# Scattering the rows of a 32-expert layer by place, with the experts taken from the last down

### What does this kernel compute?

```python
def _moe_core(x, gate_w, w13, w2):          # x 1024 x 256, I = 128, E = 32, K = 4
    T = x.shape[0]
    N = T * K
    C = 2 * N // E                           # 256 seats
    scores = jax.nn.softmax(jnp.einsum('th,eh->te', x, gate_w), axis=-1)
    topk_w, topk_ids = jax.lax.top_k(scores, K)
    topk_w = topk_w / jnp.sum(topk_w, axis=-1, keepdims=True)
    flat_ids, flat_w = topk_ids.reshape(-1), topk_w.reshape(-1)
    order = jnp.argsort(flat_ids)
    sorted_eid, tok = flat_ids[order], order // K
    counts = jnp.zeros((E,), jnp.int32).at[flat_ids].add(1)
    starts = jnp.cumsum(counts) - counts
    pos = jnp.arange(N) - starts[sorted_eid]
    buf = jnp.zeros((E, C, 256), x.dtype).at[sorted_eid, pos].set(x[tok], mode='drop')
    g, u = jnp.split(jnp.einsum('ech,ehf->ecf', buf, w13), 2, axis=-1)
    eo = jnp.einsum('eci,eih->ech', jax.nn.silu(g) * u, w2)
    out_slots = eo[sorted_eid, pos]
    return jnp.zeros_like(x).at[tok].add(out_slots * flat_w[order][:, None])
```

### Which lines change?

The scatter runs by places: first the highest seat of every tile's tokens, then the second, and so on, with a semaphore for each place. The experts are taken from the last (31) down. A token that goes to expert 31 has it as its highest seat, so the rows of the last expert are whole after the first place, those of expert 30 after the second, of 29 after the third and of 28 after the fourth; SyncE waits for the place that an expert needs before it loads the rows. The first three experts (`EARLY`) run one at a time, without the software pipeline; the other 29 run in the pipeline as before. The turning of the table without a seat and the copy of it go between the products of the first expert, and the 32 diagonals are made in two halves behind the first and the second expert.

```diff
--- before.py
+++ after.py
@@ -327,6 +327,7 @@
         ZERO_FIRST = 7
         KEY_BANKS = (0, 1, 2, 3, 0, 1, 4, 5, 6, 7, 4, 5, 6, 7, 4, 6)
         KEY_GROUPS = (6, 12, 16)
+        EARLY = TOP1 - 1
         G = (2, 2, F2 // P, F3 // P)
         TURNS = [(NT[L] - G[L]) // G[L] for L in range(4)]
 
@@ -410,6 +411,10 @@
 
         def halves(L):
             return 2 * tiles(L)
+
+        def expert_at(k):
+
+            return E1 - 1 - k
 
         EXPERT = 2 * (NT0 + NT1)
         HALVES = EXPERT + E1
@@ -547,20 +552,24 @@
                     sp.wait_ge(sem("wd_lo"), tiles(2))
                 else:
                     sp.wait_ge(sem("ew_lo"), k - 3)
-                sp.dma_start(e_w[k % 4], a["w1"][k]).then_inc(sem("slot_in", k % 4), 16)
+                sp.dma_start(e_w[k % 4], a["w1"][expert_at(k)]).then_inc(sem("slot_in", k % 4), 16)
 
             def expert_rows(k):
 
+                if k < TOP1:
+                    sp.wait_ge(sem("seated", k), 16 * B)
                 if k >= 3:
                     sp.wait_ge(sem("e_turn"), k - 2)
                     sp.wait_ge(sem("e_dest"), k - 2)
-                sp.dma_start(e_x[:, k % 3, :, :], seats[k * CAPACITY:(k + 1) * CAPACITY, :].rearrange("(p c) d -> p c d", c=CT))\
+                at_row = expert_at(k) * CAPACITY
+                sp.dma_start(e_x[:, k % 3, :, :], seats[at_row:at_row + CAPACITY, :].rearrange("(p c) d -> p c d", c=CT))\
                     .then_inc(sem("ex_in", k % 3), 16)
 
             def last_row(k):
 
                 sp.wait_ge(sem("e_y"), k + 1)
-                sp.dma_start(last_rows[k:k + 1, :], e_y[k % 3][P - 1:P, CT - 1, :]).then_inc(sem("last", k % 3), 16)
+                e = expert_at(k)
+                sp.dma_start(last_rows[e:e + 1, :], e_y[k % 3][P - 1:P, CT - 1, :]).then_inc(sem("last", k % 3), 16)
 
             def back(t):
 
@@ -573,7 +582,6 @@
             def loads_1():
                 for k in range(4):
                     expert_weights(k)
-                sp.wait_ge(sem("seated"), 16 * B * TOP1)
                 for k in range(3):
                     expert_rows(k)
                 for k in range(E1):
@@ -738,11 +746,11 @@
             inv_sqrt(3)
             pool.wait_ge(sem("seats_zero"), 16 * sum(ZERO_PIECES))
             pool.wait_ge(sem("seat"), 2)
-            for t in range(B):
-                for i in range(TOP1):
+            for i in range(TOP1):
+                for t in range(B):
                     nc.gpsimd.indirect_dma_start(seats, bass.IndirectOffsetOnAxis(ap=m_to[:, t, i:i + 1], axis=0),
                                                  x_rows[:, t, :], None, bounds_check=E1 * CAPACITY - 1, oob_is_err=False)\
-                        .then_inc(sem("seated"), 16)
+                        .then_inc(sem("seated", i), 16)
             for k in range(E1):
                 pool.wait_ge(sem("e_dest"), k + 1)
                 pool.wait_ge(sem("e_y"), k + 1)
@@ -1097,16 +1105,23 @@
                 whole_weights()
                 expert_split(0)
                 expert_split(1)
-                over_copy()
                 expert_x(0)
-                for k in range(E1):
+                for k in range(EARLY):
+                    expert_silu(k)
+                    expert_split(k + 2)
+                    expert_h(k)
+                    if k == 0:
+                        over_copy()
+                    expert_out(k)
+                    expert_x(k + 1)
+                for k in range(EARLY, E1):
                     if k + 1 < E1:
                         expert_x(k + 1)
                     expert_silu(k)
                     if k + 2 < E1:
                         expert_split(k + 2)
                     expert_h(k)
-                    if k:
+                    if k > EARLY:
                         expert_out(k - 1)
                 expert_out(E1 - 1)
 
@@ -1556,11 +1571,17 @@
 
             def experts():
                 expert_turn(0)
-                for k in range(E1):
+                for k in range(EARLY):
+                    expert_gate_up(k)
+                    if k == 0:
+                        turn_over()
+                    expert_down(k)
+                    expert_turn(k + 1)
+                for k in range(EARLY, E1):
                     if k + 1 < E1:
                         expert_turn(k + 1)
                     expert_gate_up(k)
-                    if k:
+                    if k > EARLY:
                         expert_down(k - 1)
                 expert_down(E1 - 1)
 
@@ -1694,7 +1715,6 @@
             router(1)
             shared()
             whole_weights()
-            turn_over()
             experts()
 
             def keep_busy(n, k):
@@ -1705,7 +1725,7 @@
 
             def no_seat():
 
-                pe.wait_ge(sem("back_diag"), 1)
+                pe.wait_ge(sem("back_diag"), 2)
                 pe.wait_ge(sem("wT_half"), 4)
                 pe.wait_ge(sem("e_y"), E1)
                 for i in range(3):
@@ -2441,10 +2461,13 @@
             link(ins)
             link(add_ffn(1)(0))
             add_ffn(1)(1).then_inc(sem("shared_read"), 1)
-            for t in range(B):
-                for i in range(TOP1):
-                    ins = nc.vector.tensor_scalar(diag(t, i), ident[:, :], m_w[:, t, TOP1 - 1 - i:TOP1 - i], None, ALU.mult)
-            ins.then_inc(sem("back_diag"), 1)
+
+            def back_diagonals(part):
+
+                for t in part:
+                    for i in range(TOP1):
+                        ins = nc.vector.tensor_scalar(diag(t, i), ident[:, :], m_w[:, t, TOP1 - 1 - i:TOP1 - i], None, ALU.mult)
+                ins.then_inc(sem("back_diag"), 1)
 
             def expert_x(k):
 
@@ -2453,7 +2476,7 @@
                     nc.vector.scalar_tensor_tensor(e_xT[:, k % 2, 1, c, :], ps[:, k % 2, c * CAPACITY:(c + 1) * CAPACITY],
                                                    normw[:, c:c + 1], e_xT[:, k % 2, 0, c, :], ALU.mult, ALU.subtract)\
                         .then_inc(sem("e_xlo"), 1)
-                nc.vector.tensor_scalar(m_dest[:, k, :], e_x[:, k % 3, :, D + k], -1.0, NOWHERE, ALU.mult, ALU.add)\
+                nc.vector.tensor_scalar(m_dest[:, k, :], e_x[:, k % 3, :, D + expert_at(k)], -1.0, NOWHERE, ALU.mult, ALU.add)\
                     .then_inc(sem("e_dest"), 1)
 
             def expert_split(k):
@@ -2481,7 +2504,14 @@
             expert_split(0)
             expert_split(1)
             expert_x(0)
-            for k in range(E1):
+            for k in range(EARLY):
+                expert_gated(k)
+                expert_split(k + 2)
+                expert_h(k)
+                if k < 2:
+                    back_diagonals(range(4 * k, 4 * k + 4))
+                expert_x(k + 1)
+            for k in range(EARLY, E1):
                 if k + 1 < E1:
                     expert_x(k + 1)
                 expert_gated(k)
```

### What did one profiled run look like?

One profiled execution on the slowest core, in us unless ns is written; L12 is line 12 of the kernel. 1 busy time (PEld: TensorE's weight loads), 2 busy tenths in 40 slices (PEclk: granted clock), 3 DMA queues, 4 the chain that ended last, 5 costly groups with the idle time before them and its releaser, 6 DMA issues.

```text
span 1011.3 us, 17167 instructions
## 1 busy us (share of the span) xinstructions
PE 844.6 (84%) x6369; PEld 526.1 (52%) x6369; DVE 678.9 (67%) x1402; ACT 520.6 (51%) x840; POOL 327.4 (32%) x267
## 2 busy tenths in 40 slices
PE   5978999867308787797978999889799899999997
PEld 3434665454206666574545555555355555555654
DVE  7995889777916777276346479767777657744444
ACT  4714355444307787336568743664456885433332
POOL 2631333322663555303035662101455235100000
PEclk9987999987758999897789999999999999999999
DMA  8974443310235777331013453111465445433332
GB/s 270 328 267 110 124 117 110 88 48 1 90 126 191 236 253 239 119 115 49 16 32 125 123 163 110 60 48 33 125 188 157 126 128 176 136 95 110 94 103 80
DMA packets 60191, 129.12 MB, mean 128 GB/s; under 512 B 9267, under 2 KB 25025, under 8 KB 60114
## 3 DMA queue, kind: packets, MB, share of 16 engines
q1 hardware_dynamic: 55506, 119.17, 38.0%
q0 software_dynamic: 4608, 8.94, 2.4%
HBM read 83.95 MB, written 48.27 MB: 131 GB/s over the span
## 4 chain that ended last, share of the span: by engine, by line
PE 44%; DVE 17%; issue 15%; ACT 9%; POOL 7%; DMA 6%; SPq 1%; POOLq 0%; ACTq 0%; DVEq 0%
PE ps L1450 17%; PE ps L1466 8%; DMA arena<-seats 4%; POOL seats L743 3%; PE ps L1809 2%; DVE x L2298 2%; PE ps L1795 1%; PE ps L1729 1%; PE ps L1393 1%; PE ps L1537 1%; POOL arena L706 1%; POOL W L762 1%; ACT arena L1294 1%; DVE stats L2016 1%; PE ps L1354 1%
## 5 line engine op out<-in xcount | busy, mean ns | idle before, releaser
L1450 PE MATMUL ps<-turned_buf,W 128*128 128x512 f16 x576 | 133.8, 382 | 3.8 <-ACT ctx_sb L1016 1.7
L1450 PE MATMUL ps<-turned_buf,wb 128*128 128x512 f16 x576 | 132.6, 379 | 2.5 <-DVE ctx_sb L2282 2.0
L2282 DVE SCALAR_TENSOR_TENSOR ctx_sb<-ps,ctx_sb 128x512 f32<-128x512 f32 x96 | 66.2, 690 | 101.0 <-PE ps L1450 74.0
L2289 DVE TENSOR_TENSOR ctxT<-ctx_sb,ctxT 128x512 f16<-128x512 f32 x96 | 72.3, 753 | 62.7 <-ACT ctxT L1024 62.2
L762 POOL TENSOR_SCALAR W<-W 128x768 f32<-128x768 f32 x32 | 69.7, 2179 | 126.6 <-ACT wb L1036 65.6
L1024 ACT ACTIVATE ctxT<-ctx_sb 128x512 f16<-128x512 f32 x96 | 60.2, 627 | 93.9 <-DVE ctx_sb L2282 93.8
L1016 ACT ACTIVATE ctx_sb<-ps 128x512 f32<-128x512 f32 x96 | 57.2, 596 | 97.6 <-PE ps L1450 97.4
L1450 PEld LDWEIGHTS ps<-turned_buf,W 128*128 128x128 f16 x576 | 55.6, 99 | 65.4 <-issue 5.3
L1393 PE MATMUL ps<-turned_buf,W 128*128 128x512 f16 x360 | 87.2, 396 | 2.5 <-issue 2.5
L1450 PEld LDWEIGHTS ps<-turned_buf,wb 128*128 128x128 f16 x576 | 55.3, 98 | 62.3 <-DVE ctx_sb L2282 3.0
L750 POOL DMA_INDIRECT slots<-arena x64 | 62.2, 972 | 59.6 <-ACT arena L1087 48.8
(11 more groups left out here) (411 smaller groups left out, 1698.4 us busy)
## 6 DMA issues: line engine op xcount, KB each, us to landing
W<-in_w SPq DMA_DIRECT2D x77, 384.0 KB, 3.6
seats<-k_st SPq DMA_DIRECT2D x8, 1152.0 KB, 10.9
arena<-seats SPq DMA_DIRECT2D x32, 288.0 KB
kept<-W SPq DMA_DIRECT2D x24, 384.0 KB, 4.1
kept<-wb SPq DMA_DIRECT2D x24, 384.0 KB, 4.2
W<-kept SPq DMA_DIRECT2D x24, 384.0 KB
wb<-kept SPq DMA_DIRECT2D x24, 384.0 KB
wb<-in_w SPq DMA_DIRECT2D x18, 384.0 KB, 11.0
```

The lines of the kernel that those rows point to most:

```text
L1450: last = nc.tensor.matmul(bank(4 + n), w4[k % 4][:, w, n * D + c * P:n * D + (c + 1) * P], x16[:, i, c, half * HALF:(half + 1) * HALF], st ...
L2282: nc.vector.scalar_tensor_tensor(h_g[:, g % 2, :], bank(5), 1.0 / WSCALE, h_s[:, g % 2, :], ALU.mult, ALU.mult).then_inc(sem("gated"), 1)
L2289: nc.vector.tensor_tensor(h_16[:, g % 2, 1, :], h_g[:, g % 2, :], h_16[:, g % 2, 0, :], ALU.subtract)\
```

### What were the times without the change?

| | |
|---|---|
| time, median of 3 runs | 1019.78 us (1016.92 to 1020.14) |
| the profiled execution's own time | 1013.12 us |
| its span | 1011.3 us |
| mean granted TensorE clock | 0.943 |
| TensorE matmul busy | 844.6 us (84%) |
| VectorE busy | 678.9 us (67%) |
| ScalarE busy | 520.6 us (51%) |
| GpSimd busy | 327.4 us (32%) |
| waiting for the rows of the experts, share of the chain that ended last | 4% |
| the scatter to `seats`, share of that chain | 3% |

### What was expected?

GpSimd's scatter was taken to set the end where the change acts; three pipeline turns out, 10.1 us, minus 1 us for the third expert's overrun, gave 9.1 us less: 1010.7 us, range 1006.5 to 1016.0.

### Did it help?

Change in run time: -1.3%.

| | before | after |
|---|---|---|
| time, median of 4 runs | 1019.53 us (1016.92 to 1020.14) | 1006.12 us (1004.52 to 1008.01) |
| the profiled execution's own time | 1013.12 us | 1007.44 us |
| its span | 1011.3 us | 1005.6 us |
| mean granted TensorE clock in it | 0.943 | 0.942 |

The ratio is 0.9867, with a 95% interval of 0.9838 to 0.9896: the medians are 13.4 us apart, where 9.1 us were forecast, and the new one is 0.4 us under the low end of the range. The profiled execution of the kernel before, with 1013.12 us, was 6.4 us faster than the median of its other executions; the profiled one of the changed kernel was 1.3 us slower than its median. So the two profiles are less far apart than the medians.

The account below looks back on a forecast made before the run.

Parts of the forecast that it names:

- When the early rows arrive: GpSimd's scatter: rows of the first three experts can be in the core at about 271.3, 281.8 and 292.3 us.
- Three experts fit, with 1 us lost because the third overruns: Experts during the scatter: each takes about 9 us, under the 10.5 us between places; 1 us taken for the third's overrun.
- Three turns of the pipeline: Experts' pipeline: three of its steps, 3.38 us each, go, so 10.1 us less.
- The sum: Whole kernel: 10.1 us gained in the experts' pipeline minus 1 us for the third expert's overrun, 9.1 us less.
- The scatter and everything behind the experts "keep their lengths": The scatter itself and all stages after the experts: claimed to keep their lengths.
- the rival for what is left: TensorE work in the scatter's pause raises the granted clock behind it: 4 us or more less; no chance given.
- The way to slower: Singly run experts at half clock, 13 to 15 us each, fourth 10 to 12 us late: about 1022 us; slower 0.04.
- the 9 us forecast: One singly run expert in the scatter at 0.50 clock: products some 6 us, with transposes and evacuations about 9 us.

### Why was the prediction right in its mechanism and wrong in its range?

The main cause of the measured gain is that the first three experts' transposes and products, which used to wait for all 32 indirect scatters, now run while GpSimd is still scattering. From the first scatter to the last expert's gate and up the time fell from 154.0 to 144.4 us, by 9.6 us. In this order of scatter and experts it is the waits by place that do it. With the new order of scatter and experts but one wait for everything, the kernel was as slow as before (ratio 1.0017, interval 0.9997 to 1.0036). With that order and the waits by place, and nothing else of the change, it was faster by about as much as with all of it (ratio 0.9893, against 0.9905 for the whole change beside it).

**When the early rows arrive: right.** The prediction put the rows of the first three experts at 271.3, 281.8 and 292.3 us, by a pace of 1.31 us for each scatter and the waits behind it. The transposes started at 270.92, 281.49 and 291.99 us, in a profile whose scatter began 0.7 us earlier. The first and the third waited for their rows; the second started only when the first expert's down product was done, and that its rows come in time to the place forecast is seen in the kernel with the waits by place alone: there TensorE waited for them until 282.00 us, 25.0 us behind the first scatter, as forecast. The Trainium skill, DMA: Bandwidth & Descriptors, in "Latency and other measured facts", puts the first byte of a DMA issued by GpSimd at about 1 us, for the work of building it. The traces here don't mark the first byte; they show GpSimd busy for 0.97 us with each of the 32, mostly 1.28 us from one start to the next, and 2.45 us from the start of the last to its landing.

**Three experts fit, with 1 us lost because the third overruns: right in size, wrong in cause.** The third expert's last product ended at 301.8 us, before the fourth's rows were in, so it overran nothing. The fourth's gate and up still came 306.24 - 256.1 = 50.1 us behind the first scatter, against 305.92 - 256.77 = 49.1 us for the first expert's before. That 1 us is within the wait for the fifth expert's rows (1.64 us), which the pipeline wants transposed ahead of the fourth's products. They were issued after the fourth's rows and a load of weights, and took 4.69 us; before, the first experts' rows were issued together and TensorE had them after 2.92 us. The two other profiles of the changed kernel agree: with a wait of 2.20 us the fourth's gate and up came 50.3 us behind the first scatter, with 1.00 us it came after 49.4 us.

**Three turns of the pipeline: right in sum.** The remaining 28 steps took (400.53 - 306.24) / 28 = 3.37 us each, against 3.38 us before. The sum was 9.1 us and the trace shows 9.6 us. With 2.3 us between single profiles of this stretch in kernels of nearly the same speed (155.2 us before, 152.9 us with the 60 idle products described below), half a microsecond more or less means nothing.

**But not each of the three is worth a turn.** By that reckoning, two singly run experts should cost 3.4 us more than three. They cost far less: 50.2 us from the first scatter to the fourth expert's gate and up, against 50.1, 50.3 and 49.4 us in the three profiles with three. The times agree (ratio 0.9889 against 0.9888, medians 2.0 us apart), but are too loose to exclude 3.4 us. With two, the third expert is transposed during the scatter, and its products start as soon as the fourth's transposes are through, at 304.30 us; TensorE fills with them the time in which, with three, it waits for the fifth's rows.

**The scatter and everything behind the experts "keep their lengths": this is the step that failed, and with it the low end of the range.** The sum put that part at 0 us and gave it no spread. The medians came 4.3 us further apart than the 9.1 us forecast, and only 0.5 us of that is seen in the experts' stage. The range was set around the sum, with 4.2 us below it, as if only the experts' stage could move, and from one median of three executions. Behind that stage three profiles of the very same changed kernel took 603.9, 608.4 and 602.6 us, for the same 4408 matmuls. The kernel before took 599.3 us in its one profile, and two kernels of the same speed as it 602.0 us (the new order alone) and 604.7 us (the 60 idle products). So this part moves by up to 6 us without any change to it, and there is no sign in the profiles that the change makes it shorter. In one stretch of 20 us of the attention TensorE did 274 matmuls at a granted clock of 0.97 in one profile of the changed kernel and 220 at 0.66 in another.

Single executions of the changed kernel ran from 1002.5 to 1013.7 us, and of the kernel before from 1012.2 to 1025.6 us, so that a median of four of each can be some us off. The first comparison gave medians 13.4 us apart (1006.12 against 1019.53 us), the two repetitions 8.3 and 13.4 us (ratios of 0.9905 and 0.9888). The means of all executions, 14 and 34 of them, are 1007.7 and 1018.6 us, 10.9 us apart; by the spread of these times that is good to some 2 us each way (an estimate), so it would have lain in the range. Of it 9.6 us are seen in the experts' stage; the last 1 to 2 us can't be told from the spread and stay open. The profiles can't place the 13.4 us: the one profile of the kernel before is of an execution 6.4 us faster than its median. That work of TensorE during the scatter lifts the clock later, the rival for what is left, isn't borne out: 60 idle products of 128x512 put there in the old kernel didn't make it faster (1019.88 against 1018.54 us), but they ended 12.6 us before the rows came, so work up to the rows stays untested.

On such differences between executions, the Trainium skill, TensorE: Matmul & The Clock Gate, in "What's actually happening", says that the moment at which the clock changes is not tied to the start of the kernel, so the same kernel shows different counts of slow matmuls in different runs. The three profiles of one kernel agree as far as they go, with 220, 219 and 274 matmuls in that stretch at 0.66, 0.67 and 0.97; why a stretch was granted the one or the other wasn't tried here.

**The way to slower** (singly run experts of 13 to 15 us each, 1022 us in all) didn't come about: from transposes to the end of down the second took 291.14 - 281.49 = 9.7 us and the third 9.8 us, the 9 us forecast, and only the first, with the turned table in between and the splits of weights ahead, took 10.6 us.

### What carries over to other kernels?

Where a stage waits for a whole scatter, sort the scatter so that one consumer's data are complete after each part, and wait by part: here the two together, and nothing else of the change, gave all of the gain that can be seen. Count what is taken out from when the pipeline is in step again and not by whole items, since here an expert whose rows were transposed early cost nothing that could be seen behind the wait. And before a range is set, look at how far the untouched stages of one kernel differ between executions: here up to 6 us, more than half of the effect.

### What did the runs show of the hardware?

TensorE's clock fell back within a pause although it had been at the upper level: after 60 products of 128x512 that ended at 289.9 us, with 0.97 granted in the stretch from 278 to 288 us, the first transposes after 12.63 us of idling ran at the lower level (8 of them in 2.04 us, as in the kernel before, 1.97 us, without that work). Over stretches of the same work the granted clock differed between executions of one kernel: 0.66, 0.67 and 0.97 in the same 20 us of attention, with 220, 219 and 274 matmuls done. GpSimd's indirect scatters kept their 0.97 us with VectorE, ScalarE and TensorE at work beside them: the median is 972 ns before and 974 ns after.
